# A graph-attention layer: where the first edge groups' gathers and normalisations stand at the seam between its two phases

### Which function is being tuned?

```python
h = jnp.maximum(_layernorm(x, axis=-1), 0.0)
q, k, v = (feat @ W + b  for (W, b) of q, k, v)          # feat = h, 4 heads of 64
score = jnp.einsum('ehd,ehd->eh', q[src], k[dst]) / 8
a = jnp.exp(score - segment_max(score, dst)[dst])
agg = segment_sum(v[src] * (a / segment_sum(a, dst)[dst])[..., None], dst)
skip = feat @ Wskip + bskip
gate = sigmoid(concat([skip, rst, skip - rst]) @ Wg + bg)  # rst = agg
rst = gate * skip + (1.0 - gate) * rst
rst = layernorm(rst) * ln_scale + ln_bias
x = x + jnp.where(rst > 0, rst, prelu_alpha * rst)
```

### What does the change do?

Destination gathers of groups 0 and 1 are issued one a step from step `BLOCKS - 10` on (the last two of them both in step `BLOCKS - 4`), and those of group 2 two a step in the last two node steps. The roots of groups 0 and 1 move up one step, with the two ScalarE operations that seed them. Group 0's source side is normalised in step `BLOCKS - 2`, and transposed and rectified in step `BLOCKS - 1`; its destination side is normalised in step `BLOCKS - 1`, transposed after the node steps, and rectified in step `BLOCKS`. Group 1's source side is normalised in step `BLOCKS + 1`, ahead of the last block's negative part, where it followed that before.

```diff
 # GpSimd, step(k, j)
-                            if k == BLOCKS - 8 + 2 * g + r // 2:
+                            if k == min(BLOCKS - 10 + R * g + r, BLOCKS - 4) if g < 2 else k == BLOCKS - 2 + r // 2:
                                 if r == 0:
                                     gather_slot(g, g)
                                 gather_dst(g, g, r)
 # VectorE, step(k, j)
-                        if k == BLOCKS - 2 + g:
+                        if k == BLOCKS - 3 + g:
                             for n in range(3):
                                 edge_root(g - 2, g, n)
                             edge_bias(g - 2, g)
 # ScalarE, step(k, j)
                 if live(k, 1):
                     relu_transposed(k + 1, (j + 1) % 2)
-                if isinstance(k, int) and k == BLOCKS:
-                    for side in range(2):
-                        edge_relu(0, 0, side)
+                if isinstance(k, int) and k == BLOCKS - 1:
+                    edge_relu(0, 0, 0)
 ...
                 if live(k, 2):
                     x_norm(k + 2, j + 2)
-                if isinstance(k, int) and k == BLOCKS - 1:
-                    for side in range(2):
-                        edge_norm(0, 0, side)
                 if isinstance(k, int) and k in (BLOCKS - 2, BLOCKS - 1):
-                    edge_seed(k - BLOCKS, k - BLOCKS + 2)
+                    edge_norm(0, 0, k - BLOCKS + 2)
+                if isinstance(k, int) and k == BLOCKS:
+                    edge_relu(0, 0, 1)
+                if isinstance(k, int) and k == BLOCKS + 1:
+                    edge_norm(1, 1, 0)
                 if live(k, 0):
 ...
                     nc.scalar.activation(neg[:, j % 2, :], dense_u((j - 2) % UD), ACT.Relu, scale=-1.0).then_inc(neg_ready, 1)
+                if isinstance(k, int) and k in (BLOCKS - 3, BLOCKS - 2):
+                    edge_seed(k - BLOCKS + 1, k - BLOCKS + 3)
 # ScalarE, e_step(i, j)
-                if e_live(i, 1) and not e_fix(i, 1):
+                if e_live(i, 1) and not e_fix(i, 1) and e_past(i, -1):
                     edge_norm(i + 1, j + 1, 0)
 # TensorE, step(k, j); the function edge_transposes is unchanged
                 if live(k, 1):
                     transposes(k + 1, (j + 1) % 2)
+                if isinstance(k, int) and k == BLOCKS - 1:
+                    pe.wait_ge(hT_ready, 2 * BLOCKS)
+                    edge_transposes(0, 0, 0)
                 if live(k, 0):
                     project(k, j % 2)
 # TensorE, after its node steps
-            for side in range(2):
-                edge_transposes(0, 0, side)
+            edge_transposes(0, 0, 1)
             e_steady(pe, e_step, 0, GF)
```

More of the change, by code:

```diff
@@ L1456, in edge_transposes @@
                     last.then_inc(e_hTps_ready, 1)
+            transposes(0, 0)
+            pe.wait_ge(setup_done, 1)
+            step(0, 0)
+            steady(pe, step, 1, BLOCKS)
+            pe.wait_ge(setup_done, 2)
+            pe.wait_ge(edge_loaded, 16 * NEDGE)
             def edge_biases(g, j, m):
```

### What does the profiler show before the change?

How to read it: one execution, slowest core, us unless ns; L and a number is a source line. 1 busy time by engine, 2 the same in 40 slices (tenths; PEclk the granted TensorE clock), 3 DMA queues, 4 the chain that set the end, 5 groups by cost and what they waited for, 6 DMA issues and landing times. The chain is left out here.

```text
span 2157.7 us, 41262 instructions
## 1 busy us (share of the span) xinstructions
PE 2016.8 (93%) x9820; PEld 1435.8 (67%) x9820; DVE 2042.7 (95%) x6429; ACT 1777.3 (82%) x4625; POOL 1463.4 (68%) x1793
## 2 busy tenths in 40 slices
PE   5899999999999999999997999999999999999991
PEld 3677777777777777777764666666666766766760
DVE  7899999999999999999997699999999999999986
ACT  4899999999999999999996567776767776767762
POOL 4765656565656565666786568777887888888834
PEclk9999999999999999999998999999999999999995
DMA  4699999999999999999997423333333333333311
GB/s 148 163 279 280 273 277 277 277 278 270 282 286 268 277 271 283 282 270 277 302 287 175 138 94 111 110 113 102 104 111 109 110 110 106 104 111 111 111 67 49
DMA packets 124090, 412.77 MB, mean 191 GB/s; under 512 B 22080, under 2 KB 23444, under 8 KB 123984
## 3 DMA queue, kind: packets, MB, share of 16 engines
q0 software_dynamic: 56976, 177.29, 37.7%
q1 hardware_dynamic: 67008, 234.41, 28.7%
HBM read 259.41 MB, written 155.48 MB: 192 GB/s over the span
## 5 line engine op out<-in xcount | busy, mean ns | idle before, releaser
L1427 PE MATMUL y_ps<-wd_sb,hTe 128*128 128x257 f32 x3136 | 792.7, 395 | 0.0
L1427 PEld LDWEIGHTS y_ps<-wd_sb,hTe 128*128 128x128 f32 x3136 | 567.9, 191 | 150.7 <-issue 84.6
L1210 ACT ACTIVATE xn<-xt,xbias,rsqrt 128x256 f32<-128x256 f32 x784 | 406.6, 589 | 31.0 <-DVE xbias L663 26.5
L433 POOL TENSOR_TENSOR rsqrt<-rsqrt,nhalf 128x8 f32<-128x8 f32 (+1 forms) x200 | 330.7, 1654 | 15.7
L431 POOL TENSOR_TENSOR rsqrt<-moments,guard 128x8 f32<-128x8 f32 (+1 forms) x200 | 44.1, 221 | 372.2 <-DVE moments L654 359.7
L1248 ACT ACTIVATE prodT<-y_ps 128x256 f32<-128x256 f32 x784 | 288.2, 372 | 9.1 <-PE y_ps L1427 9.1
L507 POOL DMA_INDIRECT xt<-in_x,idx_b x197 | 249.8, 1268 | 59.6 <-issue 58.4
L645 DVE BATCH_NORM_STATS2 xstats<-xt 128x6 f32<-128x256 f32 x784 | 273.9, 411 | 4.2 <-DMA xt<-in_x 4.1
L613 POOL DMA_INDIRECT out_rows<-ut,idx_b x197 | 229.4, 1165 | 53.2 <-issue 52.9
L743 DVE TENSOR_TENSOR wy<-y_ps,lns_bc 128x514 f32<-128x514 f32 x392 | 248.0, 673 | 12.1 <-ACT prodT L1248 12.1
L500 POOL DMA_INDIRECT xsrc<-in_x,idx_b x196 | 214.5, 1094 | 59.1 <-issue 54.0
(11 more groups left out here) (196 smaller groups left out, 3906.8 us busy)
## 6 DMA issues: line engine op xcount, KB each, us to landing
xt<-in_x SPq DMA_DIRECT2D x196, 512.0 KB, 6.6
ut<-in_x POOLq DMA_DIRECT2D x100, 512.0 KB, 7.2
out_rows<-ut SPq DMA_DIRECT2D x100, 512.0 KB, 5.7
vs<-in_x POOLq DMA_DIRECT2D x96, 512.0 KB, 6.8
out_rows<-vs SPq DMA_DIRECT2D x96, 512.0 KB, 5.6
states<-acc SPq DMA_DIRECT2D x49, 536.0 KB, 2.9
xt<-in_x,idx_b POOLq DMA_INDIRECT x197
out_rows<-ut,idx_b POOLq DMA_INDIRECT x197, 2.5
```

Source lines behind the costliest of these rows:

```text
L433: nc.gpsimd.tensor_tensor(rsqrt2[:, b, lo:hi], rsqrt2[:, b, lo:hi], nhalf[:, lo:hi], ALU.pow).then_inc(rsqrt_ready, 1)
L1210: last = nc.scalar.activation(xn[:, b, r * F:(r + 1) * F], xt[:, j % XS, r * F:(r + 1) * F], ACT.Identity, bias=xbias[:, b, r:r + 1], scal ...
L1427: last = nc.tensor.matmul(y_ps[:, r, 0:F + 1], hT[:, b, (C * r + c) * P:(C * r + c + 1) * P], wd_sb[:, c, :], start=False, stop=(c == C - 1))
```

### How long did it take before?

| | before |
|---|---|
| median of 3 runs | 2158.82 us (2158.04 to 2163.52) |
| the profiled execution: its time, its span | 2159.43 us, 2157.7 us |
| TensorE busy | 2016.8 us (93%) |
| VectorE busy | 2042.7 us (95%) |
| ScalarE busy | 1777.3 us (82%) |
| GpSimd busy | 1463.4 us (68%) |
| mean granted TensorE clock | 0.983 |

### What was expected?

VectorE was taken to set the node phase's pace up to the seam, GpSimd with doubled gathers, and TensorE to run without a gap behind the first edge product; 7.7 + 3 = 10.7 us off 2158.8 gave 2148 us, range 2143 to 2153.5.

### Did it help?

The edit hardly moved the run time (-0.35%).

| | before | after |
|---|---|---|
| median | 2159.19 us (2157.55 to 2163.52, 8 runs) | 2151.83 us (2150.80 to 2153.79, 8 runs) |
| the profiled execution: its time, its span | 2159.43 us, 2157.7 us | 2152.04 us, 2150.3 us |
| TensorE busy | 2016.8 us | 2018.5 us |
| VectorE busy | 2042.7 us | 2041.9 us |
| ScalarE busy | 1777.3 us | 1777.1 us |

The ratio is 0.9965, 95% interval 0.9954 to 0.9976: 7.4 us faster, 0.35%, with an interval that runs from 0.24% to 0.46%. The busy times hardly move, since no work was removed; what changed is the waiting in a stretch of some 70 us at the seam.

What follows compares the result with a forecast made beforehand.

Steps and rivals of the forecast that it cites:

- the pair of gathers left in one step: Last crowded node step: two gathers still fall together, but the next block needs no bias, so nearly all 7.7 us return.
- The turn to the edges: Turn from node steps to edges: earlier roots and normalisation bring the first product of the edges about 3 us forward.
- the third group's gathers ahead of the last roots: Last two node steps, on GpSimd: these gathers precede roots VectorE already awaits 1.76 us, so part of the saving returns.
- The lag: Last node steps: doubled gathers make VectorE wait for GpSimd, about 7.7 us on the path; one a step returns nearly all.
- The step that failed: Behind the first product of the edges: TensorE is busy without a gap, so a shift there reaches the end.
- The strongest way to no gain: Last two node steps: third group's gathers delay last roots about 5 us, ScalarE stalls, the crowded pair adds; about 2161 us.

### Why was the prediction right, and what it left out?

Forecast were 2148 us, a range of 2143 to 2153.5, and a gain of over 0.3%; measured were 2151.83 us and 0.35%. The range held and the direction was right, but the forecast gain of 10.7 us came out as 7.4. One step of the sum failed, and the range held only because that loss of 3.4 us is less than the 5.5 us from the forecast to the range's upper end.

**The main cause of the gain** is GpSimd's load in the last node steps. With two destination gathers a step, VectorE's bias, which needs GpSimd's roots, took 30.16 us over four steps; with one a step it took 22.54. The forecast of 7.7 us for this was right: 7.6 us, of the 10.94 us that were won at the first product of the edges. That the pair of gathers left in one step costs nothing was right too, since no bias waits for it, and VectorE shows no wait from there to 1155 us.

**The turn to the edges** was forecast at about 3 us, and that was right: VectorE's wait for the last squares went from 4.94 us to 0.54 and 0.26, and the first product of the edges came 10.94 us earlier in all, against 10.7 forecast, which leaves 3.3 us for the turn. The reasoning behind this term, that the gain of the earlier normalisation is cut by the third group's gathers ahead of the last roots, held as well: with those gathers behind the roots, the first product came 2.56 us earlier still. So the earlier normalisation is worth about 6 us there, and the third group's gathers take some 2.6 back. That shows in the parts by themselves: with the new order at the seam alone the first product gained 6.08 us (the kernel took 2153.50 us), and with the new places of the gathers alone, the third group's among them, 4.97 (2155.78 us). The lag is the larger term, but of the two parts of the change by themselves the new order was worth more, since the new places carry the third group's gathers with them.

**The step that failed** is the last one: that behind the first product TensorE is busy without a gap, so that a shift there reaches the end. It was read from the kernel before, where TensorE still had a projection to do when the first product came. The change moved TensorE's work ahead of the second query matmuls forward by 16.4 us (its end from 1182.6 to 1166.1) and the product that releases them by only 10.9, and a gap of 4.59 us opened in front of them. After it the granted clock was 0.50, the low one of TensorE's two levels, for some 8 us: the query matmuls took 3.78 us where they had taken 1.88, and from their start to the second product it was 10.79 us where it had been 6.65. These 4.14 us are offset in part, since the query matmuls now start 0.79 us after the first product, where it was 1.51. So 3.42 of the 10.94 us were given back, and 7.52 us remained, close to the 7.4 us of the measurement. With 10 throw-away matmuls ahead of that gap, in the changed kernel, the clock stayed at 1.00, the same stretch took 6.76 us, and the kernel took 2148.18 us. That the gap costs through the clock is thereby shown, and the forecast of 2148 us was about the time without it.

The kernel before had such a stretch too: TensorE waited 4.23 us ahead of the transposes of group 0's destination side, and its granted clock was 0.50 from 1166 to 1172 us. It cost nothing at the first product, for which VectorE, at 1180.88, waited for no one, and TensorE had 1.81 us of idle time again ahead of the second product's matmuls. The change put the half clock where the second product waits for the matmuls.

**The strongest way to no gain**, that the third group's gathers hold the last roots up by about 5 us, and with the stalls eat all that was won (2161 us), was right in kind and too large: the wait of the last rows for GpSimd grew from 1.76 to 2.60 us with the whole change, and to 4.47 us with the gathers moved alone, and even then the kernel was 3.6 us faster (2155.78 us). What those gathers cost the first product in the whole change is 2.56 us, and ScalarE's stall ahead of the earlier normalisation is 2.54 us, where it stalled 2.71 ahead of the later one.

The Trainium skill, "TensorE: Matmul & The Clock Gate", section "What's actually happening", knows two levels of this clock and none between. The traces agree: windows of 2 us show 0.50 or 1.00, and values between them where a change falls within the window; in windows of 0.25 us the changed kernel shows 0.50 up to 1179.00, 0.77 in the next, and 1.00 from 1179.25 on.

### What carries over to other kernels?

Where a helper engine sits just below the pace of the bound engine, as GpSimd does here with 0.6 us to spare a step, extra work goes in at one portion (here one gather) a step; two a step made the helper the bound. When the work at a seam is moved forward, look at the next engine downstream for a gap that was not there before: on TensorE the price of a gap can be the half clock behind it (here 4.14 us more from the query matmuls to the second product), even where its length costs nothing. And measure such a gain at two or three successive landmarks, since the first one here showed 10.9 us of which 7.5 were left one product later.

### What did the runs show of the hardware?

A shorter gap did not keep the clock up: after 2.03 us of idle time, with the third group's gathers moved away, the granted clock fell to 0.50 all the same, between 1168 and 1174 us, when TensorE had already started again at 1166.62. With the new order at the seam alone, also after 2.03 us, it was 0.50 from 1174.75 to 1178 us. What the half clock cost in the first of these is not shown, since VectorE also waited 7.41 us for late rows there. Stretches at half clock also came at different places in runs of nearly the same program (at 0.61 over 1152 to 1156 us in the run with 16 throw-away matmuls, at 0.50 from 1145 to 1148 us in the changed kernel, none from 1100 to 1190 us in the run with 10), which may be part of the 3 us between the fastest and the slowest run of the changed kernel; that was not tested.
